# Reordered hidden rounds, shifted tokens by transfers, and tokens centred in the rounded format

## The edit

The shifted tokens are brought by two transfers for each chunk into a part of `XS` that is free at that time. ScalarE rounds them (`main_of_tokens`), GpSimd or VectorE makes the rest (`rest_of_tokens`), and TensorE makes two products with a rounded `centre_r`. The order of the calls in the turn and in the rounds is another one on all engines; the tables of Gelu and Exp are loaded by a small instruction ahead (`load_table`); the last second product goes to another bank (`back_bank`); the first tiles of the second layer are begun in other places of the first layer's rounds.

```diff
...
@@ -1067,6 +1082,15 @@
             sp.dma_start(VA[0:W, n % 4], VB[0:W, n % 4]).then_inc(va_own[n % 4], 16)
             sp.dma_start(VA[W:P, (n + 1) % 4], VB[W:P, n % 4]).then_inc(va_bef[n % 4], 16)
 
+        def shifted_tokens(l, c):
+
+            g, (b, o) = l * M + c, place(c)
+            sp.wait_ge(x1_r, l * N + max(TC * (c + 1), l * NT))
+            if c >= 2:
+                sp.wait_ge(h2x_r, g - 1)
+            sp.dma_start(h2[l][0:D // 2, c % 2, :], X1[0:D // 2, b, o:o + CH]).then_inc(h2_r[c % 2], 16)
+            sp.dma_start(h2[l][D // 2:D, c % 2, :], X1[D // 2:D, b, o - 1:o - 1 + CH]).then_inc(h2_r[c % 2], 16)
+
         def store(c):
 
             b, o = c // NC, c % NC * TC
@@ -1074,15 +1098,26 @@
             sp.dma_start(out_v[:, b:b + 1, o:o + TC, :], zo[:, c % 2:c % 2 + 1]).then_inc(s_out[c % 2], 16)
 
         sp.wait_ge(qb_r, B * NC)
+        shifted(0, 0)
+        shifted(0, 1)
         for l in range(L):
-            shifted(l, 0)
-            shifted(l, 1)
             for n in range(N):
                 if n % TC == 1 and n // TC + 2 < M:
                     shifted(l, n // TC + 2)
+                if n in (N - 8, N - 7):
+                    shifted_tokens(l, n - (N - 8))
                 values(l, n)
-        for c in range(M):
-            store(c)
+            shifted_tokens(l, 2)
+            shifted_tokens(l, 3)
+            for c in range(M):
+                if c + 4 < M:
+                    shifted_tokens(l, c + 4)
+                if l == 0 and c < 2:
+                    shifted(1, c)
+                if l and c >= 2:
+                    store(c - 2)
+        store(M - 2)
+        store(M - 1)
         for p in range(2):
             sp.wait_ge(s_out[p], 16 * M // 2)
 
@@ -1107,18 +1142,13 @@
             pool.wait_ge(ssr, g + 1)
             nc.gpsimd.tensor_tensor(rn16[:, n % 2, :], ss16[:, n % 2, :], mhalf[:], ALU.pow).then_inc(rn_r, 1)
 
-        def shifted_tokens(l, c):
-
-            b, o = place(c)
-            pool.wait_ge(x1_r, l * N + TC * (c + 1))
-            pool.wait_ge((add_r, rn_r)[c], (l + 1) * N)
-            nc.gpsimd.tensor_copy(h2[0:D // 2, c % 2, :], X1[0:D // 2, b, o:o + CH]).then_inc(h2_r, 1)
-            nc.gpsimd.tensor_copy(h2[D // 2:D, c % 2, :], X1[D // 2:D, b, o - 1:o - 1 + CH]).then_inc(h2_r, 1)
-            pool.wait_ge(h2_r, 2 * (l * M + c) + 2)
-
         def rstd(l, c):
             pool.wait_ge(hv_r, l * M + c + 1)
             nc.gpsimd.tensor_tensor(hrs[:], hvar[:], mhalf[:, 0:TC], ALU.pow).then_inc(hr_r, 1)
+
+        def rest_of_tokens(l, c):
+            pool.wait_ge(h2m_r, l * M + c + 1)
+            nc.gpsimd.tensor_tensor(tokens_rest(c), h2[l][:, c % 2, :], tokens_main(c).bitcast(F32), ALU.subtract).then_inc(h2x_r, 1)
 
         def rest_of_hidden(l, c, k):
             pool.wait_ge(hidm_r, 3 * (l * M + c) + k + 1)
@@ -1145,29 +1175,29 @@
             j = t + 4
             if 0 <= j < N:
                 add_parts(l, j)
-                if j == N - 1:
-                    shifted_tokens(l, 0)
                 power(l, j)
+            if j == N - 2:
+                rest_of_tokens(l, 0)
 
         def round(l, c):
             if l == 0 and c == 2:
                 split(1, 0)
-            if l == 0 and c == 5:
-                power(1, 0)
+            if l == 0 and c == 6:
+                power(1, 1)
             if l == 1 and c + 1 < M:
                 join(c + 1)
             if c + 2 < M:
                 rstd(l, c + 2)
             if c + 1 < M:
                 rest_of_hidden(l, c + 1, 0)
+                if l == 0 and c in (3, 5):
+                    add_parts(1, (c - 3) // 2)
+                if l == 0 and c == 4:
+                    power(1, 0)
                 rest_of_hidden(l, c + 1, 1)
+                rest_of_hidden(l, c + 1, 2)
                 if l == 1 and c:
                     sum_rstd(c - 1)
-                rest_of_hidden(l, c + 1, 2)
-            if l == 0 and c in (3, 5):
-                add_parts(1, (c - 3) // 2)
-            if l == 0 and c == 6:
-                power(1, 1)
 
         first_steps = last_batch["pool"]
         first_steps(lambda t: attend(0, t))
...
@@ -1243,13 +1274,17 @@
                                                 bias=nmx[:, k:k + 1])
                 last.then_inc(e_r, 1)
 
-        def shifted_tokens(l, c):
-
-            b, o = place(c)
-            act.wait_ge(x1_r, l * N + TC * (c + 1))
-            act.wait_ge(ce_mm, l * M + c - (0 if c == 2 else 1))
-            nc.scalar.activation(h2[0:D // 2, c % 2, :], X1[0:D // 2, b, o:o + CH], ACT.Copy).then_inc(h2_r, 1)
-            nc.scalar.activation(h2[D // 2:D, c % 2, :], X1[D // 2:D, b, o - 1:o - 1 + CH], ACT.Copy).then_inc(h2_r, 1)
+        def main_of_tokens(l, c):
+            g = l * M + c
+            act.wait_ge(h2_r[c % 2], 32 * (g // 2 + 1))
+            if c < 2:
+                if l:
+                    act.wait_ge(w1_mm, 3 * l * M)
+            elif c == 2:
+                act.wait_ge(add_r, (l + 1) * N)
+            else:
+                act.wait_ge(ce_mm, g)
+            nc.scalar.activation(tokens_main(c), h2[l][:, c % 2, :], ACT.Copy).then_inc(h2m_r, 1)
 
         def keep_centred(l, c):
             g = l * M + c
@@ -1286,6 +1321,10 @@
                 act.wait_ge(w2_mm, g - 1)
             nc.scalar.activation(hid_main[:, c % 2, k, :], hid[:, k, :], ACT.Copy).then_inc(hidm_r, 1)
 
+        def load_table(k, func):
+
+            nc.scalar.activation(table[:, k:k + 1], mean1[:], func).then_inc(table_set, 1)
+
         def squares_of_sum(c):
             act.wait_ge(s_t, c + 1)
             if c:
@@ -1295,6 +1334,7 @@
         def attend(l, t):
             if l == 0 and t == -3:
                 act.wait_ge(ini, 4)
+                nc.scalar.activation(centre_r[:], centre[:], ACT.Copy).then_inc(centre_set, 1)
             if l == 0 and t == -1:
                 act.wait_ge(ini, 5)
             if t + 5 < N and (t + 5) % TC == 0:
@@ -1309,64 +1349,73 @@
                 squares(l, t + 4)
             if t in (N - 4, N - 3):
                 squares_of_centred(l, t - (N - 4))
+                main_of_tokens(l, t - (N - 5))
+            if t == N - 3:
+                main_of_norm(l, 0)
             if 0 <= t + 1 < N:
                 keep_pT(l, t + 1, 1)
             if 0 <= t + 3 < N:
                 values(l, t + 3)
-            if t == N - 3:
-                main_of_norm(l, 0)
             if 0 <= t + 2 < N:
                 exps(l, t + 2)
+            if t == N - 6:
+                main_of_tokens(l, 0)
 
         def turn(l):
 
             output(l, N - 2)
-            keep_pT(l, N - 1, 0)
-            keep_pT(l, N - 1, 1)
             if l == 0:
                 act.wait_ge(hid_set, 1)
+            load_table(l, ACT.Gelu)
+            keep_pT(l, N - 1, 0)
+            gelu(l, 0, 0)
+            keep_pT(l, N - 1, 1)
             main_of_norm(l, 1)
-            gelu(l, 0, 0)
+            main_of_hidden(l, 0, 0)
             output(l, N - 1)
             gelu(l, 0, 1)
-            main_of_hidden(l, 0, 0)
-            shifted_tokens(l, 2)
+            main_of_hidden(l, 0, 1)
             gelu(l, 0, 2)
-            main_of_hidden(l, 0, 1)
             main_of_hidden(l, 0, 2)
 
         def round(l, c):
             ahead, mid = c + 2 < M, c + 1 < M
             if c and ahead:
-                shifted_tokens(l, c + 2)
-            if mid:
-                gelu(l, c + 1, 0)
-            if ahead:
                 keep_centred(l, c + 2)
                 squares_of_centred(l, c + 2)
             if mid:
+                gelu(l, c + 1, 0)
+            if c == 0:
+                keep_centred(l, 2)
+                squares_of_centred(l, 2)
+            if c + 3 < M:
+                main_of_tokens(l, c + 3)
+            if mid:
                 main_of_hidden(l, c + 1, 0)
+            if l == 0 and c in (3, 5):
+                squares(1, (c - 3) // 2)
             if l == 0 and c == 6:
                 values(1, 0)
+            if l == 1 and c and mid and ahead:
+                squares_of_sum(c - 1)
             if mid:
                 gelu(l, c + 1, 1)
-                main_of_hidden(l, c + 1, 1)
-            if l == 1 and c:
-                squares_of_sum(c - 1)
-            if mid:
-                gelu(l, c + 1, 2)
             if ahead:
                 main_of_norm(l, c + 2)
             if mid:
+                main_of_hidden(l, c + 1, 1)
+                gelu(l, c + 1, 2)
+                if l == 0 and c == 6:
+                    squares(1, 2)
+                    load_table(2, ACT.Exp)
                 main_of_hidden(l, c + 1, 2)
+            if l == 1 and c and not (mid and ahead):
+                squares_of_sum(c - 1)
             if l == 0 and c == 1:
                 shifted_main(1, 0)
-            if l == 0 and c in (3, 5):
-                squares(1, (c - 3) // 2)
             if l == 0 and c == 7:
                 queries_keys(1, 0)
                 values(1, 1)
```

(159 more changed lines are left out.)

## The computation

```python
def shift_token(t):
    t1, t2 = jnp.split(t, 2, axis=-1)
    t2 = jnp.pad(t2, ((0, 0), (1, 0), (0, 0)))[:, :-1]
    return jnp.concatenate([t1, t2], axis=-1)

def _layer(x, wqkv, qs, ksc, wo, lg, lb, w1, b1, w2, b2):
    h = shift_token(x)
    ...
    o = local_attention(q, k, v)
    x = x + o @ wo
    h = shift_token(x)
    mu = h.mean(-1, keepdims=True)
    var = h.var(-1, keepdims=True)
    h = (h - mu) / jnp.sqrt(var + 1e-05) * lg + lb
    h = h @ w1 + b1
    a, g = jnp.split(h, 2, axis=-1)
    h = a * jax.nn.gelu(g, approximate=False)
    x = x + h @ w2 + b2
    return x
for l in range(2):
    x = _layer(x, ...)
x = _layernorm(x0 + x)
```

## Baseline

| | |
|---|---|
| time, median of 3 runs (lowest to highest) | 913.82 us (913.65 to 914.5) |
| the profiled execution | 915.08 us, span 913.2 us |
| granted TensorE clock, mean | 0.982 |
| busy: TensorE, its weight loads, VectorE, ScalarE, GpSimd | 94%, 77%, 72%, 69%, 61% |
| chain that ended last | TensorE 78%, VectorE 9%, issue 5%, ScalarE 4%, GpSimd 3% |
| first layer's centring products (first start) | 460.2 us |
| second layer's centring products (last start) | 884.5 us |

### One profiled run, no edit

One profiled execution on the slowest core, in us unless ns is written; L12 is line 12 of the kernel. 1 busy time (PEld: TensorE's weight loads), 2 busy tenths in 40 slices (PEclk: granted clock), 3 DMA queues, 4 the chain that ended last, 5 costly groups with the idle time before them and its releaser, 6 DMA issues.

```text
span 913.2 us, 21743 instructions
## 1 busy us (share of the span) xinstructions
PE 862.6 (94%) x8607; PEld 701.1 (77%) x8607; DVE 659.9 (72%) x1030; ACT 625.8 (69%) x1362; POOL 553.6 (61%) x311
## 2 busy tenths in 40 slices
PE   5999999997999999999989987999999999989996
PEld 4877877785788888888877765788888888877664
DVE  6345454538998999999854457898999999964555
ACT  2455555463788788788867754888788788867663
POOL 3615445425777777677643566677777677654675
PEclk9799999999999999999999999999999999999998
DMA  7200100101122211111110001122111211110001
GB/s 250 67 1 24 35 25 1 24 1 36 25 48 49 48 38 44 42 37 37 38 25 12 13 0 36 26 48 49 43 40 40 48 37 38 37 25 1 23 24 46
DMA packets 28852, 33.77 MB, mean 37 GB/s; under 512 B 6312, under 2 KB 17490, under 8 KB 28498
## 3 DMA queue, kind: packets, MB, share of 16 engines
q1 hardware_dynamic: 26866, 29.91, 13.5%
q10 hardware_dynamic: 1888, 2.49, 0.8%
HBM read 9.05 MB, written 2.10 MB: 12 GB/s over the span
## 4 chain that ended last, share of the span: by engine, by line
PE 78%; DVE 9%; issue 5%; ACT 4%; POOL 3%; DMA 0%; POOLq 0%; DVEq 0%; ACTq 0%
PE ps L1688 7%; PE ps L1738 7%; PE ps L1698 6%; PE ps L1619 6%; PE ps L1674 6%; PE ps L1721 6%; PE ps L1620 4%; PE ps L1621 4%; PE ps L1655 3%; PE ps L833 2%; PE ps L1715 2%; PE ps L1745 2%; PE ps L1749 2%; PE ps L1746 2%; PE ps L1762 2%
## 5 line engine op out<-in xcount | busy, mean ns | idle before, releaser
L1108 POOL TENSOR_TENSOR rn<-ss,mhalf 128x16 f32<-128x16 f32 x64 | 186.2, 2910 | 30.0 <-DVE ss L1412 29.3
L1242 ACT ACTIVATE prb<-ps,nmx 128x128 f32<-128x128 f32 x512 | 138.6, 391 | 1.0 <-DVE nmx L1435 0.9
L1217 ACT ACTIVATE pT<-ps 128x512 f32<-128x512 f32 x128 | 77.8, 608 | 66.4 <-PE ps L1688 66.3
L1103 POOL TENSOR_TENSOR tcos<-spent_main,spent_rest 128x1024 f32<-128x1024 f32 x32 | 76.1, 2377 | 61.8 <-DVE qkn L1420 56.8
L1103 POOL TENSOR_TENSOR qkr<-rc,rs 128x1024 f32<-128x1024 f32 x32 | 76.0, 2376 | 57.4 <-DVE qkn L1420 57.4
L1619 PE MATMUL ps<-wqkv_main,hT_rest 128*128 128x512 f32 x192 | 88.3, 460 | 6.1 <-ACT tsin L1226 4.3
L1435 DVE TENSOR_REDUCE nmx<-ps 128x4 f32<-128x512 f32 x128 | 82.2, 684 | 14.8 <-PE ps L1721 14.8
L1688 PE MATMUL ps<-ident,prb 128*128 128x128 f32 x512 | 82.8, 285 | 0.3 <-ACT oT L1204 0.3
L1738 PEld LDWEIGHTS ps<-VA,pT 128*64 128x64 f32 x1024 | 64.5, 137 | 21.7 <-issue 21.6
L1127 POOL TENSOR_TENSOR hid_rest<-hid,hid_main 128x512 fp32r<-128x512 f32 x48 | 61.9, 1301 | 28.6 <-ACT hid_main L1287 28.6
L1620 PE MATMUL ps<-wqkv_rest,hT_main 128*128 128x512 f32 x192 | 76.6, 399 | 0.0
(11 more groups left out here) (210 smaller groups left out, 2270.2 us busy)
## 6 DMA issues: line engine op xcount, KB each, us to landing
VA<-VB SPq DMA_DIRECT2D x128, 130.0 KB, 2.3
hT<-XS SPq DMA_DIRECT2D x32, 128.0 KB, 2.3
out<-VB SPq DMA_DIRECT2D x8, 256.0 KB, 2.3
XS<-in_L_ffn_wqkv SPq DMA_DIRECT2D x2, 768.0 KB, 4.3
xin<-in_L_attn_x SPq DMA_DIRECT2D x3, 512.0 KB, 4.0
rel_q<-in_c_rel ACTq DMA_DIRECT2D x1, 1024.0 KB, 7.7
XS<-in_c_rot SPq DMA_DIRECT2D x1, 1024.0 KB
w<-in_L_ffn_w SPq DMA_DIRECT2D x1, 682.0 KB
```

The source lines that it names most:

```text
L1103: nc.gpsimd.tensor_tensor(qkr[l], rc[l], rs[l], ALU.add).then_inc(add_r, 1)
L1108: nc.gpsimd.tensor_tensor(rn16[:, n % 2, :], ss16[:, n % 2, :], mhalf[:], ALU.pow).then_inc(rn_r, 1)
L1242: last = nc.scalar.activation(prb[:, n % 2, k, :], ps[:, BS + f, h * P:(h + 1) * P], ACT.Exp, bias=nmx[:, k:k + 1])
```

## A guess before measuring

The prediction took the kernel to be bound by TensorE, busy 94% of the span. Savings of 9.6 + 5 + 3 + 3 = 20.6 us gave 893 us, with 885 to 902 holding it 8 times in 10.

## Measured

The kernel now needs 1.2% less time.

The changed kernel took 903.09 us (median of 4 runs, 902.55 to 903.37), beside 913.97 us for the kernel before in runs on the same chip: a ratio of 0.988, with a 95% interval of 0.9863 to 0.9897. That is 10.9 us less, about half of the 20.6 us of the forecast, and just outside its range of 885 to 902 us.

A forecast was written before the change was run, and what follows sets the result against it.

The forecast's parts named there:

- The centring, forecast at 9.6 us: Centring on TensorE: two rounded products hold the queue 0.46 us instead of 1.12, about 0.6 us less for each of 16 chunks.
- The tokens by transfers, forecast at 5 us: TensorE's waits for copied shifted tokens, 3.6 us on ScalarE and 2.6 on GpSimd: 5 of these 6.2 come back.
- the prediction's strongest counter-case: Transfer, rounding and rest come late and centring stalls TensorE: 3.4 us in each of 12 chunks, 41 us, about 934 us total.
- The turn into the second layer, forecast at 3 us: First projection after the turn waited 4.3 us for query and key squares; making them earlier and preloading the exponential's table saves 3.
- The rests and the last sums, forecast at 3 us: TensorE's waits for rests of the normed tokens, 2.8 us, and for the last sums, 2.3 us, fall together by 3.

## Review

### Why the prediction was wrong

**The main cause.** Most of the gain of 10.9 us comes from two places in the first layer's rounds where one call in an engine's in-order list held up others. ScalarE's squares of the second layer's first tile stood for VectorE's rotation, with the copies of the shifted tokens behind them; GpSimd's power for the second tile stood last in its round, with VectorE's work waiting for it. In the kernel before, with only these two calls moved (the squares by one round, the power from the end to the head of a round), the time fell from 913.89 to 905.53 us, 8.4 us. In the changed kernel, with only the power put back, it rose from 903.09 to 910.14 us. The first place the change clears in another way: it calls the rotation at the head of its round, where it ends at 517.9 us, and the squares follow at 519.75 without a wait; this move was not taken back by itself. The parts do not add up: the two moves and the rounded products, each alone in the old order, give 8.4 and 4.6 us, more than the whole, and both shorten the same round of 13.89 us (to 8.87 and 12.11). The rounded centring, which was to bring nearly half of the forecast, brought nothing to the changed kernel's time: with the centring in full float again it took 902.98 us.

**The centring, forecast at 9.6 us: the step that failed.** It failed twice. The size: the prediction set a duration, 1.12 us for the float product, against an interval from start to start, 0.23 us for a rounded one. From start to start, centring to second matmul behind it, the rounded pair took 0.71 us and the float product 1.09, so TensorE saves 0.38 us and not 0.6 for each chunk; with the rounded products alone in the old order a second-layer round went from 10.57 to 10.18 us, and the kernel gained 4.6 us. From the same rows, the float product holds the queue about 0.86 us (1.09 less one step of 0.23), and a rounded one 0.23 to 0.24: a factor of about 3.7. The Trainium skill, page "FP8 and Floating Point Precision", section "TensorE Precision Notes", gives a true float32 product four passes. The trace agrees in that the factor of 3.7 is near four; it writes two records for a float product, and these the prediction took for two passes.

The place: the saving was taken to come off the end because TensorE was busy 94% of the span. In the new order TensorE is not what most rounds hang on. Behind the centring it waits for ScalarE's squares, which come when ScalarE's list lets them: in a first-layer round the variance started 2.43 us after the rounded centring and 2.42 us after the float one. In the second layer's rounds of 10.45 us the chain goes through GpSimd, VectorE and ScalarE, with 0.66 us of TensorE's; with one addition of GpSimd's moved out of that loop the round fell to 9.82 us and the kernel to 900.95 us, and with the float centring on top they stayed at 9.83 and 900.36 us. Only in four places (the two turns into the hidden stages and two first-layer rounds) did the rounded products save 0.4 us each. The 1.5 us that this makes were lost again in one round, which took 10.91 us beside 9.40 with the float centring, with the clock at the lower level for about 4 us, right behind TensorE's wait for squares of 0.95 us (0.60 with the float centring). That the total came out at just nothing is thus partly chance as far as is known: whether the shorter centring brought the lower clock with it was not tested.

**The tokens by transfers, forecast at 5 us: the waits went as forecast, for a partial reason.** TensorE's waits for copied tokens, 6.2 us before, are gone (1.4 us for the residual stream stand in their place), and the transfers were not late, as the prediction's strongest counter-case feared: they landed 2.2 to 2.9 us after their issue, and ScalarE's rounding of the tokens shows no wait. What the transfers are worth in time was not measured by itself. And 3.4 us of the 6.2 were one wait, and its origin was not the copying: ScalarE stood 2.7 us for a rotation with the copies behind it in its list. Moving those squares, with the copies left as they were, took the round from 13.89 to 8.87 us. These 5.0 us are more than the wait; the rows behind it ran at the lower clock (granted 0.55 over 3 us).

**The turn into the second layer, forecast at 3 us: a gain of 4.6 us, for another reason.** The prediction read the releaser of TensorE's wait, the squares, and took it as the cause. With the third tile's squares, rotation and product back in their old places and the table loaded late the kernel took 902.55 us, no more than with them early. The cause lay further back: VectorE's scaling of the second tile waited for GpSimd's power, 2.9 us long and last in GpSimd's list, and the last layer output, the maxima and the rotation stood behind that scaling. With the power alone put back the turn went from 6.75 to 11.73 us; with it moved in the kernel before, together with the squares, from 11.36 to 6.74, though the round ahead of the turn then took 1.7 us more.

**The rests and the last sums, forecast at 3 us: hardly a gain.** TensorE's waits for them went from 2.8 to 1.8 and from 2.3 to 2.9 us, but the second layer's rounds lost only 0.1 us each, since their loop lies elsewhere (through GpSimd's addition, as above), and the end became 1.5 us longer. In the trace the last sums' centring starts 0.7 us after its input, behind a scaling that holds its bank, and takes 2.05 us instead of 1.16, at the lower clock. No run tried that by itself.

**What stays open.** The 1.7 us gained in each of the two turns into the hidden stages were not isolated. The traces show that a wait of 1.3 us for GpSimd's copies is gone from each and one of 0.7 us for the residual stream has come, and the rounded products save 0.4 us there; the rest was not tried.

### What to carry to other kernels

A wait's releaser is where the chain is entered, not its cause: follow it back through what stood ahead of that instruction in its engine's list, until something is found that was late by its place alone. Before a saving on the busiest engine is counted, look for the loop from one round to the same place in the next; if that engine has little of it, the saving turns into waiting. And compare like with like: what an instruction holds its engine for is read from start to start, not from its duration.

### What the runs showed of the hardware that was not expected

The clock that TensorE was granted made single waits dearer than they look. Over slices of 1 us between 455 and 575 us, the kernel before has three stretches of about 4 us at half clock, two of them right behind TensorE's waits of 3.4 and 4.3 us; the changed kernel has one, and the kernel before with the two calls moved has none. In such a stretch one rounded product followed the next after 0.43 us instead of 0.23. So the round with the wait of 3.4 us took 5.0 us longer than without it.

The same code is not always followed by the same clock. The other stretch of the kernel before, at 477 us, stands behind a wait of 1.04 us. The same wait of 1.04 us stands in the second layer of the same trace (820 us) and, in the first layer, in the trace with the two calls moved (1.03 us, the same code up to there), and there the clock stays full. And runs whose rounds are otherwise alike differ by one such stretch: the same first-layer round took 10.91 us in the trace of the changed kernel and 9.40 us with the float centring. A difference of 1 to 1.5 us between two single traces is therefore to be checked against the granted clock before it is put down to an edit.
